# Two transformer layers on eight cores: row maxima in two halves, low-part passes last, a mask moved to TensorE, whole weight blocks, and new instruction orders

**Profile.** One profiled execution on the slowest core, in us unless ns is written; L12 is line 12 of the kernel. 1 busy time (PEld: TensorE's weight loads), 2 busy tenths in 40 slices (PEclk: granted clock), 3 DMA queues, 4 the chain that ended last, 5 costly groups with the idle time before them and its releaser, 6 DMA issues.

```text
span 184.8 us, 3968 instructions; the slowest of 8 cores (182.0 to 184.8 us)
## 1 busy us (share of the span) xinstructions
PE 169.8 (92%) x1496; PEld 149.1 (81%) x1496; DVE 127.9 (69%) x307; ACT 88.8 (48%) x199; POOL 79.9 (43%) x87
## 2 busy tenths in 40 slices
PE   7449998999999799979999999999899999999992
PEld 2139986777677599879999975888789999999991
DVE  0367999993644359986888578788844877784571
ACT  2041697999479546251554740263763131333430
POOL 8201037395977966300134247030677531333440
PEclk9957999999999999999999999999999999999998
DMA  4794001150093053500030222002000000010001
GB/s 98 128 357 160 0 4 20 67 170 5 4 298 117 2 174 92 163 4 0 0 83 10 81 86 83 6 8 78 4 0 0 4 0 2 4 57 0 4 0 57
DMA packets 5082, 11.21 MB, mean 61 GB/s; under 512 B 516, under 2 KB 1736, under 8 KB 5064
## 3 DMA queue, kind: packets, MB, share of 16 engines
q1 hardware_dynamic: 4920, 10.25, 19.0%
q0 software_dynamic: 144, 0.72, 1.2%
HBM read 10.44 MB, written 0.52 MB: 59 GB/s over the span
## 4 chain that ended last, share of the span: by engine, by line
PE 66%; DVE 16%; issue 5%; DMA 4%; ACT 3%; POOL 3%; POOLq 0%; SPq 0%; DVEq 0%; ACTq 0%
PE bank L762 7%; PE bank L763 6%; PE bank L764 6%; PE bank L332 4%; DMA prob<-w_at 4%; PE bank L349 4%; PE bank L832 4%; PE bank L183 4%; PE bank L834 4%; PE bank L833 4%; PE bank L421 3%; PE bank L236 3%; PE bank L377 3%; PE bank L403 2%; PE bank L338 2%
## 5 line engine op out<-in xcount | busy, mean ns | idle before, releaser
L268 POOL TENSOR_TENSOR wff_lo<-wstage,wff_hi 128x768 fp32r<-128x768 f32 x19 | 35.1, 1855 | 24.6 <-ACT wff_hi L264 24.6
L762 PE MATMUL bank<-xT_hi,wff_hi 128*128 128x256 f32 x152 | 44.2, 291 | 0.0
L763 PE MATMUL bank<-xT_lo,wff_hi 128*128 128x256 f32 x152 | 42.8, 282 | 0.0
L764 PE MATMUL bank<-xT_hi,wff_lo 128*128 128x256 f32 x152 | 42.7, 281 | 0.0
L820 POOL TENSOR_TENSOR h_lo<-late,h_hi 128x256 fp32r<-128x256 f32 x22 | 16.1, 737 | 31.1 <-ACT h_hi L797 31.1
L762 PEld LDWEIGHTS bank<-xT_hi,wff_hi 128*128 128x128 f32 x152 | 28.6, 188 | 0.6 <-issue 0.2
L763 PEld LDWEIGHTS bank<-xT_lo,wff_hi 128*128 128x128 f32 x152 | 28.7, 189 | 0.0
L764 PEld LDWEIGHTS bank<-xT_hi,wff_lo 128*128 128x128 f32 x152 | 28.6, 188 | 0.0
L797 ACT CAST h_hi<-late 128x256 fp32r<-128x256 f32 x38 | 15.1, 406 | 25.5 <-DVE late L815 18.6
L788 ACT ACTIVATE late<-bank 128x256 f32<-128x256 f32 x38 | 14.0, 382 | 18.6 <-PE bank L764 18.5
L832 PE MATMUL bank<-wff_hi,h_hi 128*128 128x256 f32 x76 | 22.3, 293 | 0.4 <-POOL h_lo L820 0.3
(11 more groups left out here) (125 smaller groups left out, 351.2 us busy)
## 6 DMA issues: line engine op xcount, KB each, us to landing
wstage<-w_moe SPq DMA_DIRECT2D x11, 384.0 KB, 3.1
wstage<-w_ff SPq DMA_DIRECT2D x8, 384.0 KB, 3.5
prob<-w_at SPq DMA_DIRECT2D x4, 256.0 KB, 8.5
sel<-c_sel POOLq DMA_DIRECT2D x1, 704.0 KB, 5.9
x_res<-x_in SPq DMA_DIRECT2D x2, 256.0 KB, 6.3
out<-x_res SPq DMA_DIRECT2D x2, 256.0 KB, 2.1
late<-wq SPq DMA_DIRECT2D x1, 256.0 KB
consts<-c_all SPq DMA_DIRECT2D x1, 200.0 KB, 5.2
```

The source lines that it names most:

```text
L268: nc.gpsimd.tensor_tensor(wff_lo[:, slot_of(n), :], wstage[:, n % STAGES, :], wff_hi[:, slot_of(n), :].bitcast(F32), ALU.subtract).then_in ...
L762: pe.matmul(o, wh, xh, start=(c == 0), stop=False)
L763: pe.matmul(o, wh, xl, start=False, stop=False)
L764: mm = pe.matmul(o, wl, xh, start=False, stop=(c == NC - 1))
```

**Starting point.**

| what | value |
|---|---|
| time, median of 3 runs (lowest to highest) | 186.82 us (186.33 to 186.87) |
| the profiled execution's own time | 186.55 us |
| its span on the slowest core (all cores) | 184.8 us (182.0 to 184.8) |
| PE busy | 169.8 us, 92% |
| DVE / ACT / POOL busy | 127.9 / 88.8 / 79.9 us |
| `keep_busy` matmuls (L183) | 42, 13.5 us busy |
| PE idle ahead of the transposes of `x_norm` (L236) | 7.8 us |
| wait of PE longest at one place | 4.9 us, for DVE `x_norm` |

**Reference program.**

```python
# x: (16, 256, 256)
x = x + attn0(layernorm(x))   # 16 heads of 16, rope, causal softmax, wo
x = x + ffn0(layernorm(x))    # silu(x @ gate) * (x @ up) @ down, 1024 wide
x = x + attn1(layernorm(x))   # 16 query and 4 key/value heads, biases, causal
x = x + moe1(layernorm(x))    # 8 experts of 176, the best 2 of 8 by score, softmax weights
# attn0: softmax(q @ k.T / 4 + causal) @ v
# attn1: y has the width of the 4 key/value heads, (y @ Wo + bo)
# moe1:  sum over experts of w[e] * ((silu(x @ W1[e].T) * (x @ W2[e].T)) @ W3[e].T)
```

**Modification.** Five things are changed at once. First, layer 0 transposes the row maxima of 8 heads at a time: VectorE splits them into high and low parts before the transpose (`v_split`) rather than after it (`v_m`), and the main scores of the first half wait for that half alone. Second, in the products of the feed-forward, of the scores of the router and of the attention's output, the passes with the low part of the activations come last and only they wait for it; the router's two passes with the high part become one of 16 columns. Third, in layer 1 the causal mask is added to the transposed scores by a bf16 matmul (`pe_masks_t`), and GpSimd's select on the probabilities is gone. Fourth, `x_in`, the weights and `out` are laid out block by block in DRAM. Fifth, the lists of all engines are ordered anew; the fillers go from 42 to 37 matmuls. Smaller: transposes start per tile of 128 rows, and the division of layer 1 and the comparison of the router take both tiles in one instruction.

The functions:

```diff
-                for j in range(NT):
+            for j in range(NT):
+                pe.wait_ge(S.xn, NT * s + j + 1)
+                for c in range(NC):
...
-            src = w_ff0[:, n, :] if n < PIECES0 else w_moe[:, n - PIECES0, :]
+            src = w_ff0[n] if n < PIECES0 else w_moe[n - PIECES0]
...
+            def pe_masks_t(pe, s, p, *banks):
+
+                for half, bank in enumerate(banks):
+                    g, kind, heads = A.unit(2 * p + half)
+                    n = len(heads)
+                    o = ps[bank][:, 0:n * (T if kind == "A" else P)].rearrange("p (h k) -> p h k", h=n)[:, :, 0:P]
+                    pe.matmul(o, maskb[:, :], identb.rearrange("p (o n) -> p o n", o=1).to_broadcast([P, n, P]),
+                              start=True, stop=False, skip_group_check=True)
...
+            def pe_mT(pe, s, G, bank):
+                pe.wait_ge(S.max_split, 2 * (2 * s + G if L == 0 else s) + 2)
                 for j in range(NT):
-                    mm = pe.transpose(ps[bank][0:MAXES, j * P:(j + 1) * P], R.negm[:, s, j, :], ident[:, :])
+                    mm = pe.transpose(ps[bank][:, j * P:(j + 1) * P], R.negr[:, j, :].bitcast(F32), ident[:, :])
...
+                G = p // 3 if L == 0 else s
+                if p == 0 or p == 3 and L == 0:
+                    pe.wait_ge(S.maxT_hi, (2 * s + G if L == 0 else s) + 1)
...
+                                          start=(L == 0), stop=False, skip_group_check=True)
...
+                                               R.mT[b:b + SLOT, G, queries], start=False, stop=True,
...
-                pe.wait_ge(S.masked, s * NG + g + 1)
+                if L == 0:
+                    pe.wait_ge(S.masked, s * NG + g + 1)
+                else:
+                    pe.wait_ge(S.exps, A.done(s, g))
...
                 w = min(QC, P)
-                for c in range(max(1, QC // P)):
-                    for j in range(NT):
+                for j in range(NT):
+                    pe.wait_ge(S.divided, NT * s + j + 1)
+                    plain(pe)
+                    for c in range(max(1, QC // P)):
                         mm = pe.transpose(ps[bank][0:w, c * T + j * P:c * T + (j + 1) * P],
                                           R.on[s][:, j, c * w:(c + 1) * w], ident[:, :])
...
-                pe.wait_ge(S.oT_lo, s + 1)
+                pe.wait_ge(S.oT_hi, s + 1)
...
+                first = L == 0
+                for part_ in range(2):
+                    if part_:
+                        pe.wait_ge(S.oT_lo, s + 1)
+                    for j in range(NT):
+                        o = ps[bank][:, j * E:(j + 1) * E]
+                        for c in range(nch):
+                            xs = (R.oT_hi, R.oT_lo)[part_][0:w, c * T + j * P:c * T + (j + 1) * P]
+                            for t in (wat_hi, wat_lo)[0:2 - part_]:
+                                mm = pe.matmul(o, xs, wo_at(t, L, c), start=first,
+                                               stop=(part_ == 1 and j == NT - 1 and c == nch - 1),
+                                               skip_group_check=True)
+                                first = False
                 mm.then_inc(S.o_ps, 1)
...
-            def act_m(act, s, bank):
-                act.wait_ge(S.maxT_ps, s + 1)
-                nc.scalar.copy(R.mT[0:MAXES, s, :], ps[bank][0:MAXES, 0:T]).then_inc(S.maxT_hi, 1)
+            def act_m(act, s, G, bank):
+                act.wait_ge(S.maxT_ps, (2 * s + G if L == 0 else s) + 1)
+                if L == 0 and s:
+                    for main_done in S.main_ps:
+                        act.wait_ge(main_done, 3 * G + 3)
+                nc.scalar.copy(R.mT[:, s if L else G, :], ps[bank][:, 0:T]).then_inc(S.maxT_hi, 1)
...
-            def v_m(dve, s, bank):
-                dve.wait_ge(S.maxT_hi, s + 1)
-                for r in range(0, A.SP, SLOT):
-                    lo = nc.vector.tensor_tensor(R.mT[r + 32:r + 32 + H, s, :], ps[bank][r:r + H, 0:T],
-                                                 R.mT[r:r + H, s, :].bitcast(F32), ALU.subtract)
-                lo.then_inc(S.maxT_lo, 1)
+            def v_split(dve, s, G):
+
+                q, c0, n = (2 * s + G, 8 * G, 8) if L == 0 else (s, 0, H)
+                dve.wait_ge(S.row_max, s * U + (6 * G + 6 if L == 0 else U))
+                if q:
+                    dve.wait_ge(S.maxT_ps, q)
+                parts = R.negr[:, :, :].rearrange("p j (a r) -> p j a r", r=SLOT)
+                hi, lo = (parts[:, :, :, r + c0:r + c0 + n] for r in (0, 32))
+                src = R.negm[:, s, :, :].rearrange("p j (a r) -> p j a r", r=HEADS0)[:, :, 0:5:4, c0:c0 + n]
+                nc.vector.tensor_copy(hi, src).then_inc(S.max_split, 1)
+                dve.wait_ge(S.max_split, 2 * q + 1)
+                nc.vector.tensor_tensor(lo, src, hi.bitcast(F32), ALU.subtract).then_inc(S.max_split, 1)
...
+                if L == 1:
+                    src = ps[banks[0]][:, 0:NT * P].rearrange("p (j h d) -> p j h d", j=NT, h=H)
+                    inv = R.rinv[:, s, :, 0:H].rearrange("p j (h o) -> p j h o", o=1)
+                    dve.wait_ge(S.oN_ps, NT * s + NT)
+                    nc.vector.reciprocal(inv, src[:, :, :, HD:HD + 1]).then_inc(S.rinv, 1)
+                    dve.wait_ge(S.rinv, s + 1)
+                    nc.vector.tensor_tensor(R.on[s][:, :, 0:QC].rearrange("p j (h d) -> p j h d", h=H),
+                                            src[:, :, :, 0:HD], inv.to_broadcast([P, NT, H, HD]),
+                                            ALU.mult).then_inc(S.divided, NT)
+                    return
...
+                for part_ in range(2):
+                    pe.wait_ge((S.xT_hi, S.xT_lo)[part_], s + 1)
+                    for j in range(NT):
+                        o = ps[bank][:, j * 2 * NEXP:(j + 1) * 2 * NEXP].rearrange("p (a e) -> p a e", a=2)
+                        for c in range(NC):
+                            xs = (xT_hi, xT_lo)[part_][:, s, c * T + j * P:c * T + (j + 1) * P]
+                            g = wat[:, :, c * E + 12 * HD:c * E + 12 * HD + NEXP]
+                            if part_ == 0:
+                                pe.matmul(o, xs, g, start=(j == 0 and c == 0), stop=False, skip_group_check=True)
+                            else:
+                                mm = pe.matmul(o[:, 0, :], xs, g[:, 0, :], start=False,
+                                               stop=(j == NT - 1 and c == NC - 1), skip_group_check=True)
                 mm.then_inc(S.scores_ps, 1)
...
-                    pe.wait_ge(S.xT_lo, s + 1)
+                    pe.wait_ge(S.xT_hi, s + 1)
...
-                for c in range(NC):
-                    c0 = (n * NC + c) * P
-                    wh, wl = (w[:, slot, c0:c0 + P] for w in (wff_hi, wff_lo))
-                    xh, xl = (t[:, s, c * T:(c + 1) * T] for t in (xT_hi, xT_lo))
-                    pe.matmul(o, wh, xh, start=(c == 0), stop=False)
-                    pe.matmul(o, wh, xl, start=False, stop=False)
-                    mm = pe.matmul(o, wl, xh, start=False, stop=(c == NC - 1))
+                for x_part, w_part in ((0, 0), (0, 1), (1, 0)):
+                    if m == 0 and n == 0 and x_part:
+                        pe.wait_ge(S.xT_lo, s + 1)
+                    for c in range(NC):
+                        c0 = (n * NC + c) * P
+                        mm = pe.matmul(o, (wff_hi, wff_lo)[w_part][:, slot, c0:c0 + P],
+                                       (xT_hi, xT_lo)[x_part][:, s, c * T:(c + 1) * T],
+                                       start=(x_part + w_part + c == 0), stop=(x_part == 1 and c == NC - 1))
...
-                pe.wait_ge(S.h_lo, i + 1)
+                pe.wait_ge(S.h_hi, i + 1)
                 slot = slot_of(first + m)
                 dh, dl = (w[:, slot, 2 * NC * P:] for w in (wff_hi, wff_lo))
+                outs = [ps[bank][:, j * E:(j + 1) * E] for j in range(NT)]
                 for j in range(NT):
-                    o = ps[bank][:, j * E:(j + 1) * E]
-                    hi, lo = (t[:, i % 4, j * P:(j + 1) * P] for t in (R.h_hi, R.h_lo))
-                    pe.matmul(o, hi, dh, start=(m == 0 and j == 0), stop=False, skip_group_check=True)
-                    pe.matmul(o, hi, dl, start=False, stop=False, skip_group_check=True)
-                    mm = pe.matmul(o, lo, dh, start=False, stop=(m == NM - 1 and j == NT - 1), skip_group_check=True)
+                    hi = R.h_hi[:, i % 4, j * P:(j + 1) * P]
+                    pe.matmul(outs[j], hi, dh, start=(m == 0 and j == 0), stop=False, skip_group_check=True)
+                    pe.matmul(outs[j], hi, dl, start=False, stop=False, skip_group_check=True)
+                pe.wait_ge(S.h_lo, i + 1)
+                for j in range(NT):
+                    mm = pe.matmul(outs[j], R.h_lo[:, i % 4, j * P:(j + 1) * P], dh, start=False,
+                                   stop=(m == NM - 1 and j == NT - 1), skip_group_check=True)
```

(208 more changed lines are left out.)

1116 lines of the change are left out of this document (478 added, 638 removed).

**Estimate beforehand.** TensorE was taken to bound the kernel through the feed-forwards, with gains only where it waits or runs fillers: 186.8 - 1.0 - 1.3 - 2.0 + 0.2 - 0.7 = 182.0 us, with 8 chances in 10 between 177.0 and 187.0 us.

**After the run.** Faster: a run takes 3.1% less time than it did.

The changed kernel takes 180.87 us (median; 180.72 to 181.38), the kernel before beside it 186.84 us (186.33 to 187.02). The ratio is 0.9689, with a 95% interval of 0.9662 to 0.9716: 6.0 us less. In what follows, single executions in which one group of cores was disturbed are left out; of two experiments only one and two executions remain, and their times have no interval.

A forecast was written before the change was run, and what follows sets the result against it.

The forecast's parts named there:

- 1.0 us at the start: First weight block's load, 8.13 us: whole blocks double the packet size; 1.0 us off, an estimated eighth of the load.
- 1.3 us for the row maxima: Layer 0's attention: transposing per half lets ScalarE's exponentials begin after half of the maxima; 1.3 us off.
- the three terms behind them: Fillers between the layers 2.0 us off, layer 1's mask +0.2, waiting for low parts only in the last pass -0.7.
- The fillers between the layers: 13 fillers, 2.93 us on the chain; four down products of layer 0 and two filler runs there take 2.0 us off.
- +0.2 us for the mask in layer 1: Layer 1's attention: 8 added matmuls, 0.9 us, against a GpSimd step leaving the path to values; about even, +0.2.
- -0.7 us, at 0.4 us for each place: Low parts awaited only in the last pass: some 0.4 us at few chain places, again at the tail; -0.7 us.
- The strongest way to the other side: Layer 1's feed-forward: VectorE work slipping behind second sequence's mask and router work opens TensorE bubbles; 188.5 us; slower overall 0.14.

**Why the prediction was right, and which of its steps were not.**

The forecast was 182.0 us, with a range of 177 to 187; measured were 180.87 us. The direction was right, and of the gain 6.0 us came where 4.8 were forecast. That the total is so near is in part luck, as errors of its terms cancel: 1.0 us at the start was much too small, 1.3 us for the row maxima never showed, and the three terms behind them came to 2.5 us, against 2.8 measured, though the experiments bear out none of the three as I had put it.

**The main cause is the start: 3.2 us of the 6.0.** With the whole-block layout and one call moved (the second tile's norm ahead of the low part of the first weight block on VectorE), and everything else of the kernel before, the time was 183.7 us against 186.88. That kernel leads the kernel before by 3.0 us at the first residual and by 3.0 us at the last, so all of it is won ahead of the first. Its last residual of layer 0 stands at 107.96 us, the changed kernel's at 108.06, the kernel before's at 110.94. For the second sequence, then, the start accounts for all that is won up to the end of layer 0; what the other changes give and take there comes to nothing. The first sequence is further ahead by the new lists: its attention in layer 1 ends at 105.08 us, against 109.73 with the start alone.

I had put 1.0 us on the start, as an eighth of the load. The step that failed is the size of this term: I counted the shorter load and left the clock at its price, though I had read its 0.50 behind the start. The load got 1.4 us shorter (8.13 to 6.76 us on the chain), and the first product moved from 13.5 to 10.2 us. TensorE had been idle for 4.9 us, waiting for a norm that stood in VectorE's list behind a weight block still on its way; its granted clock then was 0.50 (1.2 GHz) from 12 to 16 us, and products followed each other at 0.21 us instead of 0.12. With 20 more fillers (matmuls whose result nobody reads) at that place, and loads and waits untouched, the kernel before took 184.92 us, 2.0 us less. Moving the call without the new layout won only 0.6 us, since in its profile the clock still fell; the layout without the call won 2.2 us. The Trainium skill, "TensorE: Matmul & The Clock Gate", section "What's actually happening", has a gate that passes half of the pulses after idleness, with 1.2 and 2.4 GHz as its levels. The trace agrees where the idle stretch of 4.9 us stood (0.50 behind it) and where fillers closed it (1.00). But a single long stretch isn't needed: with the call moved alone, gaps of 1.50 and 1.33 us were followed by 0.50 as well. How the 3.2 us divide between the earlier load and the clock isn't shown: with both changes seven of eight cores kept 1.00 from 12 to 16 us, and the slowest, which sets the time, fell to 0.59.

**Layer 0's row maxima by halves: I had 1.3 us, and there is no gain to be seen.** I had let the exponentials begin after half of the maxima. The first row maximum starts 3.3 us earlier than before and the first attention ends 2.9 us earlier. But the kernel with the start alone, without the halves and without the new lists, ends it at 53.5 us against 53.6, and the second sequence's attention in layer 0 at 72.8 us against 73.1. VectorE was full from 20 to 30 us before (9.67 of 10 us) and is after (10.00). A likely reason is that VectorE sets the pace there, so that an earlier start of ScalarE's work brings nothing; this is read from the traces, and no run took this part out alone.

**The fillers between the layers: the reason was wrong.** I had counted 2.93 us of fillers on the chain as time to be had and took 2.0 off. Taken out of the kernel before, they made it slower: 188.35 (one execution) against 186.54 us. They covered the wait for the second sequence's norm, which was ready at 115.2 us, as the last filler ended, and they held the clock: without them it fell to 0.50 from 116 to 120 us. A chain that follows an engine back through its own instructions shows fillers as work, though what bounds the place is the wait they hide.

**The mask and the low parts: small terms that turned out large, each within the new lists.** I had +0.2 us for the mask in layer 1, more work for TensorE against a shorter path, and had the sign wrong. With the select on GpSimd again the changed kernel took 183.44 us, 2.6 more; TensorE stood 1.39 and 1.06 us ahead of the products with the values. The kernel before had no such wait, because its list put other products between exponentials and values, 1.7 us of them for the first sequence; in the new list it is 0.3 us. For the low parts I had -0.7 us, at 0.4 us for each place, a figure that stood in no row. With the waits and passes of before the changed kernel took 182.7 to 183.0 us, about 2 more, and part of it did come at the tail, as I had said. Added to the start alone the same order gave 183.35 against 183.7 us, which is no measurable difference.

**What stays open.** Behind the start 2.8 us are left. Taking out the low parts costs about 2 us and taking out the mask 2.6; these two don't add up, so they share a part. For the low parts it is shown that they are worth little without the new lists; the mask wasn't added to the old lists, so for it this is argued from the wait alone. How the 2.8 us divide among the two, the new lists, the router's merged passes and the transposes by tile wasn't measured, nor what the lists alone would bring. With 13 fillers put into the changed kernel between the layers it took 183.75 us: 2.9 us of work there cost 2.9, but whether TensorE or VectorE limits that stretch it doesn't say.

The strongest way to the other side, new bubbles in layer 1's feed-forward, didn't come: TensorE is busy 30.00 of 30 us from 135 to 165 us.

**What to carry to other kernels.**

Price a wait at the start by its length and by what it does to TensorE's clock behind it: here 20 useless matmuls in a 4.9 us gap were worth 2.0 us, a third of what the whole change brought. Look at every core, as the slowest sets the time: of the kernel before, four cores had their first product at 10.8 to 11.3 us and spans up to 182.5 us, the four others had it at 13.0 to 13.5 us and spans up to 184.8. Don't book fillers on the chain of waits as time to be won before looking at what the instruction behind them waits for. A shorter path between two engines pays only in a list that uses it, so change and order have to be tried together, and neither can be judged by taking it out of the finished kernel alone.

**What the runs showed of the hardware.**

Between the layers, a gap of 3.0 us on TensorE (from 111 to 114.2 us, in the kernel without the 13 fillers) was followed by a clock of 0.57 from 113 to 116 us and 0.50 until 120 us, though matmuls had begun again at 114.2 us.

With the norm's second tile moved ahead of the weight block and nothing else, two gaps of 1.50 and 1.33 us, with the transposes and three fillers between them, were followed on the slowest core by a clock of 0.50 from 12 to 16 us.

VectorE's step of the norm takes 0.41 us in the median and took up to 1.996 us in the changed kernel, beside a subtraction of GpSimd. Two rows of its list of instructions:

```profile
13.70 2.32 DVE L227 TENSOR_SCALAR x_norm<-x_res,mv,rs 128x256 f32<-128x256 f32 x2
13.71 1.83 POOL L268 TENSOR_TENSOR wff_lo<-wstage,wff_hi 128x768 fp32r<-128x768 f32 x1 [0.31 <-ACT wff_hi L264]
```

The pair takes 0.72 to 0.73 us on four of the eight cores; here it took 2.32 us, 1.6 us more, beside 1.83 us of GpSimd's. TensorE waited 1.05 us for the first of the two, until 15.75 us. The Trainium skill, "SBUF — State Buffer", section "SBUF: two separate sides", says that GpSimd and some of VectorE's instructions (those in a two-port mode or with two inputs in SBUF) share a port pair that one of them holds for a whole instruction. The rows fit that; that this step of the norm is such an instruction isn't shown. Moving the weight pieces of the start away from the norm of the second sequence wasn't tried.
